# Extra, unread transposes on TensorE at four places of a transformer kernel with routed experts

**Trace summary.** The page is one execution under the profiler, slowest core; times in us unless marked ns, Lnnn a source line. Parts: engine busy times, 40 slices in busy tenths (PEclk is TensorE's granted clock), DMA queues, the critical chain, the costliest instruction groups (busy, mean ns, idle before and its releaser), DMA issues.

```text
span 980.6 us, 14548 instructions
## 1 busy us (share of the span) xinstructions
PE 804.4 (82%) x4064; PEld 476.4 (49%) x4064; DVE 509.1 (52%) x1287; ACT 445.7 (45%) x908; POOL 378.9 (39%) x426
## 2 busy tenths in 40 slices
PE   6865778758699999947699999999577659999991
PEld 4532225536477777733243333332355437777770
DVE  5895897651133333305588888886762113333321
ACT  3256785321134444454167777778341114444440
POOL 1253000077346666652411111010027716666663
PEclk9976999789799999977699999999778969999996
DMA  8927679033557777759572111110013437777766
GB/s 262 323 96 189 195 215 421 25 111 138 163 110 149 147 140 150 150 109 115 121 238 66 45 45 43 36 32 2 1 61 131 142 108 146 151 146 151 149 112 160
DMA packets 107048, 129.82 MB, mean 132 GB/s; under 512 B 19128, under 2 KB 96888, under 8 KB 106104
## 3 DMA queue, kind: packets, MB, share of 16 engines
q1 hardware_dynamic: 83960, 98.24, 35.4%
q0 software_dynamic: 23040, 31.00, 19.1%
HBM read 72.79 MB, written 56.21 MB: 132 GB/s over the span
## 4 chain that ended last, share of the span: by engine, by line
PE 50%; issue 13%; DVE 12%; POOL 10%; DMA 9%; ACT 4%; SPq 2%; POOLq 1%; DVEq 0%; ACTq 0%
PE PS L742 13%; PE PS L767 8%; POOL xbuf L1757 8%; PE PS L868 6%; PE PS L843 5%; PE PS L827 5%; DMA y0b<-stack_mem,meta_i 3%; DVE nm L1291 2%; PE PS L730 2%; PE PS L754 2%; DMA parts<-W 1%; PE PS L431 1%; PE PS L519 1%; DMA stack_mem<-parts 1%; DMA y1b<-stack_mem,meta_i 1%
## 5 line engine op out<-in xcount | busy, mean ns | idle before, releaser
L742 PE MATMUL PS<-W,stack_mem 128*128 (+1 forms) x512 | 177.6, 471 | 3.1 <-DVE stack_mem L1235 3.1
L1291 DVE TENSOR_REDUCE nm<-PS 128x1 f32<-128x512 f32 x256 | 160.4, 683 | 30.8 <-PE PS L827 30.7
L1660 ACT ACTIVATE e_mem<-PS 128x512 f32<-128x512 f32 x256 | 138.3, 596 | 45.9 <-PE PS L868 45.0
L1252 DVE TENSOR_TENSOR e_mem<-e_mem,PS 128x176 f32<-128x176 f32 x128 | 43.3, 338 | 220.6 <-ACT e_mem L1602 191.0
L1757 POOL DMA_INDIRECT xbuf<-stack_mem,idx x96 | 94.4, 983 | 135.4 <-issue 82.1
L767 PE MATMUL PS<-stack_mem,e_mem 88*128 88x256 f32 x512 | 121.3, 380 | 2.1 <-ACT e_mem L1582 2.1
L742 PEld LDWEIGHTS PS<-W,stack_mem 128*128 128x128 f32 x512 | 94.3, 195 | 36.8 <-DVE stack_mem L1235 4.4
L1592 ACT ACTIVATE stack_mem<-PS,meta_w 128x256 f32<-128x256 f32 x128 | 53.7, 470 | 117.5 <-PE PS L767 117.5
L827 PE MATMUL PS<-stack_mem 96*128 96x512 bf16 x256 | 99.9, 398 | 6.3 <-DMA stack_mem<-parts 5.0
L767 PEld LDWEIGHTS PS<-stack_mem,e_mem 88*128 88x128 f32 x512 | 92.3, 190 | 13.1 <-ACT e_mem L1582 2.6
L868 PE MATMUL PS<-stack_mem 99*128 99x512 bf16 x256 | 95.9, 383 | 2.3 <-POOL VA L1794 1.0
(11 more groups left out here) (201 smaller groups left out, 1210.2 us busy)
## 6 DMA issues: line engine op xcount, KB each, us to landing
stack_mem<-xbuf SPq DMA_DIRECT2D x64, 289.0 KB, 3.7
stack_mem<-w_dram SPq DMA_DIRECT2D x64, 176.0 KB
xbuf<-empty SPq DMA_DIRECT2D x2, 4624.0 KB, 26.4
parts<-W SPq DMA_DIRECT2D x64, 128.0 KB
W<-w_dram SPq DMA_DIRECT2D x3, 2560.0 KB, 25.3
W<-w_dram SPq DMA_DIRECT2D x2, 3584.0 KB, 12.1
stack_mem<-parts SPq DMA_DIRECT2D x32, 192.0 KB
stack_mem<-parts SPq DMA_DIRECT2D x64, 96.0 KB
```

The costliest lines, as they stand in the source:

```text
L742: last = mm(PS[:, 2 + 2 * (k % 2) + s, 0:2 * INTER], XBT[k % 2][:, c, s * P:(s + 1) * P], W13[:, bass.ds(e * (C * 2 * INTER) + c * 2 * INT ...
L1291: v.tensor_reduce(nm[:, slot % 2, x // MU, x % MU:x % MU + 1], PS[:, 3 + RING[16 * slot + x], :], AX_X, ALU.max, negate=True).then_inc(S[" ...
L1660: act_fn(E[j % 2][:, m, :], PS[:, RING[16 * u4 + 4 * j + m], :], ACT.Exp, scale=SCALE1)\
```

**Timings so far.**

| what | before |
|---|---|
| median of 3 runs | 989.0 us (986.92 to 991.38) |
| the profiled execution | 982.45 us, its span 980.6 us |
| TensorE (PE) busy | 804.4 us, 82% of the span |
| VectorE (DVE), ScalarE (ACT), GpSimd (POOL) busy | 509.1, 445.7, 378.9 us |
| mean granted TensorE clock | 0.905 of full speed |
| longest waits of PE, sum | 35.8 us for VectorE's normalised tile (L431), 22.8 us for the load of the expert's rows (L730) |

**Computes.**

```python
x = L0_attn_x                                   # (2, 512, 256) float32
x = x + 0.5 * _L0_ffn_ref(_layernorm(x), ...)   # 8 low-rank experts
x = x + _L0_attn_ref(_layernorm(x), ...)        # causal, degree 4, 16 heads
x = x + 0.5 * _L0_ffn_ref(_layernorm(x), ...)
x = x + 0.5 * _L1_ffn_ref(_layernorm(x), ...)   # routing, shared expert, 32 experts
x = x + _L1_attn_ref(_layernorm(x), ...)        # differential softmax attention
x = x + 0.5 * _L1_ffn_ref(_layernorm(x), ...)   # routing, shared expert, 32 experts
return x
```

**Patch.** A helper `keep_busy(n, bank)` issues n transposes of the 128x128 float32 identity into one PSUM bank. It is called with 14 after the sum of the second first-layer FFN, with 14 once the projections of the first attention have been copied, with 20 in front of each of the two expert stages, after a new wait of TensorE for the scatters of both halves, and with 16 in front of the second attention, after a new wait for the first part of the summed expert output.

```diff
--- before.py
+++ after.py
@@ -431,6 +431,12 @@
                         last = nc.tensor.transpose(PS[:, bank, o:o + P], XN[:, 2 * bank + h, c * P:(c + 1) * P], ident[:, :])
                 last.then_inc(S[f"xt_psum{b}"], 1)
 
+            def keep_busy(n, bank):
+
+
+                for _ in range(n):
+                    nc.tensor.transpose(PS[:, bank, 0:P], ident[:, :], ident[:, :])
+
             def ln_pair(n, b, i):
                 transpose_pair(LN_TURN[n], b, i, S[f"xn_ready{b}"], TB * n + 2 * i + 2)
 
@@ -539,6 +545,7 @@
                 ff_base(0)
                 ff_turn_gates(1, 0)
                 ff_add(1, 0)
+                keep_busy(14, 1)
                 ln_transposes(3, 0)
                 pe.wait_ge(S["shared_in"], 32)
                 route_logits(0, 0)
@@ -603,6 +610,7 @@
                         pe.wait_ge(S["a0_full"], T)
                         pe.wait_ge(S["a0_rope"], T)
                         pe.wait_ge(S["a0_v"], T)
+                        keep_busy(14, 4)
                     if pair >= 3:
 
                         pe.wait_ge(S["u0_square"], pair - 2)
@@ -781,6 +789,9 @@
                         down(e - 1, before, h if k else h - 1, first and k == 1)
                 pe.wait_ge(S["w13_in"], 64 + 16 * n)
                 pe.wait_ge(S["s_y"], T * (n + 1))
+                for r in range(2):
+                    pe.wait_ge(S[f"g_scatter{r}"], (n + 1) * 4 * TOPK * 16)
+                keep_busy(20, 3)
                 turn_x(0, 0, 0, True)
                 for k in range(NB):
                     step(k, k, 0, first=True)
@@ -793,6 +804,8 @@
                 down(NE - 1, NB - 1, NE // NB - 1, False)
 
             def attn1():
+                pe.wait_ge(S["y_sum"], 1)
+                keep_busy(16, 4)
                 ln_transposes(4, 0)
                 pe.wait_ge(S["attn1_in"], 16)
                 for r in range(8):
```

**Forecast.** No engine was taken to bound the whole kernel; slow-clock matmuls behind TensorE's waits were what could shorten. The terms 2.9 + 2 + 1.1, about 6 us, gave 983.0 us, range 978.5 to 988.0.

**Outcome.** The kernel needs nearly the same time, 0.46% less.

| | before | after |
|---|---|---|
| median (range, runs) | 989.0 us (986.92 to 991.84, 10) | 984.48 us (981.91 to 987.41, 10) |
| ratio of the runs | 1 | 0.9954, 95% interval 0.9938 to 0.997 |
| the profiled execution, its span | 982.45 us, 980.6 us | 985.34 us, 983.5 us |

What follows compares the result with a forecast made beforehand.

Steps and rivals of the forecast that it cites:

- The experts: In front of both expert stages: twenty transposes raise the clock about 3 us earlier, 1.0 us net each, 2 us together.
- The first routing: In the routing's TensorE wait: fourteen transposes nearly fill the gap, so the clock holds, saving 2.9 us.
- The second attention: Before the second attention: first eight matmuls take about 4.1 us instead of 6.28; 1.1 us counted in the sum.
- The first attention: In front of the first attention: the chain runs through stores of the parts, not TensorE, so nothing gained.
- The strongest way to slower: At the fillers: clock follows the wait as before, their delays remain, 994 us; chance of over 0.5% slower 0.04.

**Why the prediction was right, and where it was wrong.**

The forecast was 983.0 us, 6 us faster, and 984.48 us was measured, 4.5 us faster. The main cause is the filler in front of the two expert stages: with it alone the kernel took 979.96 us where the kernel before took 983.63 us (ratio 0.9962, the full change 0.9954), and with the same new waits but no transposes the ratio was 0.9997. The mechanism was right at the experts: transposes that nobody reads bring the clock up before the first large matmuls. The sum came out near, but its three terms did not, and that they cancelled is luck: forecast were 2.9 us at the first routing, 2 us at the experts and 1.1 us at the second attention. Run apart, the routing together with the first attention gave 1.3 us that is not told apart from 0, the experts 3.7 us, and the second attention nothing. The gain, 0.46% with an interval of 0.3% to 0.6%, is not the one over 0.5% to which the forecast gave the larger chance.

**The experts: right mechanism, size too small.** The forecast had 1.0 us at each of the two stages; the traces have 2.2 us at each, and the two together, run alone, gave 3.7 us. Two sizes were off. The clock was expected back 7.2 us after the filler's start, because that is how long it took when real work came first (7.3 us by the row, as 0.65 over 268 to 270 us puts the rise at 269.4 us); it was back after 3.2 and 3.8 us, so that all eight first matmuls of the stage ran fast (2.63 us instead of 5.06) and not only the later ones. And the filler was expected to delay the real transposes by 1.9 us; it took 3.96 and 4.22 us instead of 4.9, and the delay was 0.8 us each time. That this delay counts is shown by forty transposes in place of twenty: the same eight matmuls took 2.63 us as with twenty, and no gain was left (ratio 1.0001).

**The first routing: wrong step.** Fourteen transposes were said to nearly fill the gap of 3.9 us, at 0.25 us each, so that the clock would hold, for 2.9 us. That took a transpose at the slow clock as the measure for one that runs at the full clock: the fourteen took 1.69 us. TensorE was still idle for 2.40 us, and the clock fell again; the slow stretch of the routing, from its first transposes to its last large matmuls, was 11.35 us as in the trace of the kernel before, and at most 0.8 us shorter than in other traces without this filler (12.2 us). With this filler and the one of the first attention alone the kernel was 1.3 us faster by the medians, a ratio of 0.9989 whose interval (0.9976 to 1.0002) holds 1. The value of the step was right, only the filler did not reach it: with thirty transposes at this place alone, 3.44 us of filler, the clock held, the stretch fell to 8.46 us, 2.9 us less, and the kernel was 2.7 us faster (ratio 0.9977, 0.9965 to 0.999).

**The second attention: the gain went into a wait.** The forecast had 2.2 us from the first eight matmuls, of which one was allowed to be lost. They did get faster, 3.67 us instead of 6.26, as the clock was back at 445.0 us and not near 449 us, but ScalarE, which takes their result, was held by a chain with VectorE until 452.3 us in either kernel. TensorE then stood idle for 3.07 us, its clock fell, and the next matmuls ran slow in exchange. With this filler alone the ratio was 0.9998 (0.9986 to 1.0011). The step that failed is to price the faster matmuls by their own duration, without asking who takes the result and when. The profiled execution of the full change also had the stores that this attention's first loads wait for landing 4 us later than before; with the same filler alone that did not come again, and its cause stays open.

**The first attention:** nothing was forecast, as the chain runs through the stores of the parts. It was run only together with the filler of the routing, so that its own share was not measured.

**The strongest way to slower** was that the clock follows the wait as before, and the delays of the fillers remain, 994 us. It did not come, since at the experts the clock rose ahead of the stage's first large matmuls. That a filler can be too long for its wait is real all the same, as the forty transposes showed.

**What to carry to other kernels.**

Filler on TensorE paid here where TensorE's work behind a wait is itself what everybody waits for, as in front of the experts; where another engine takes the result later anyway, as in the second attention, the faster matmuls ended in another wait. Size the filler by its duration at the clock at which it will run, 0.12 us a transpose at full clock and 0.23 us at half here: to keep a clock it has to reach near the end of the wait (30 did, 14 did not), and to raise one it should hardly outlast the arrival of the data (20 paid, 40 did not). Price each place from the event that opens its stage, and run the places one by one: here three wrong terms gave nearly the right sum.

**What the runs showed of the hardware that was not expected.**

- The clock came back 3.2 and 3.8 us after the start of an unbroken filler of twenty in front of the experts, and 3.4 us after that of the sixteen in front of the second attention. With these sixteen alone it took 4.3 us, with 0.33 us of idling behind the filler and then 0.3 us of real transposes in it. In the kernel before it came back 7.3 and 7.2 us (experts) and 8.0 us (second attention) after the first real work, which had gaps of 0.78 us in it. With forty transposes it took about 5.6 us at one stage, so the moment is not fixed by the start of the work alone. That the gaps are what made the difference was not tested.
- The clock fell although TensorE had been idle for only 2.40 us, behind 1.69 us of transposes that had followed real work without a pause. With 0.66 us of idling behind thirty transposes it did not fall, nor with 1.49 us in front of the first expert stage when only the experts had a filler. The fall need not come in the wait: with the fillers of the routing and the first attention alone TensorE had been idle for 2.41 us and had then run eight transposes at full clock in 1.30 us before it fell. The Trainium skill, page "TensorE: Matmul & The Clock Gate", section "HAM oscillation — how this bites in real kernels", tells of a kernel whose clock falls in every wait for a load, so that each tile starts cold. The expert stages before the change agree in this, with 5.06 us for the eight matmuls behind the wait, which take 2.63 us at full clock.
- A row of sixteen transposes of 128x128 float32 took 3.67 us, all of it at half clock, 0.23 us each, and a row of thirty took 3.44 us at full clock, 0.115 us each.
